# Two entangling layers kept on VectorE, and four of eight weighted products on GpSimd

## The diff under test

VectorE computes the cross products (`gate_r`) and the sum of squares (`gate_m`) of the second and third layer itself, and GpSimd's part of them is gone. GpSimd makes the weighted products 1, 3, 5 and 7, VectorE 0, 2, 4 and 6. The orders of the pieces are written anew on all four engines.

```diff
-DVE_A_STEPS = 15
+DVE_A_STEPS = 21
...
-POOL_ORDER = "B1C1A1C1D1B1C1A2C1A4"
-ACT_ORDER = "B3D1B1A1C2B1D1B1C1B1A1B2D1B10A1C1B6A1B4A1B1C1B13"
-PE_ORDER = "D1B4D2B1A2B1D1B1D1B2C2B1C1B3C1B2C1B5C1B2C1B1C1B4C1B2C1B6"
-DVE_ORDER = "C1B1C1B1C1A1B1C1A1C1B1C1D1A1C1D1C1B1A1B2C1B2D1B1D1C1D1C1D1B1C1B1C1B1C1B1C1B1D1C5D2A1C3B1A2B1D1C1B1A1B1A2C1A1C1B1A1D1A1C1A1C1A1D1B1A2C2A2B2A1C1"
+POOL_ORDER = "B1A1C2B1D1C1A1C1A1C2"
+ACT_ORDER = "B4D1C1A1C1B1C1B1D1B1A1B6D1B2A1B5C1B5A1B2A1B1C1B15"
+PE_ORDER = "B1D1B3D2B1A2B2D1B1D1C2B2C1B3C1B7C1B2C3B5C1B2C1B6"
+DVE_ORDER = "C1B1C1B1C1A1B1C1B1C1A1C1A1C1D1C1B1C1B2D1B2C1B1C2D1C1A1C1B1C1B1C1B2C2B1C2D3A1D1C2A2B1D2C1B1A1B1C1A1B1A3D1A3B1A2C1A2B1A1D1A2C1A1C1A2C1B1D1A1B1C1"
...
+        ON_POOL = (1, 3, 5, 7)
...
                 yield from L(v.tensor_tensor(gate_p[:, :, :, :], st[:, :, :, HD:E],
                                   c_diag[:, l, :, 0:GW].unsqueeze(2).broadcast_to([P, 2, 4, GW]), ALU.mult))
-                v.wait_ge(S("a_cross"), 2 * b + l)
+                for c in range(2):
+                    yield from L(v.tensor_tensor(gate_r[:, c, :, :], st[:, 1 - c, :, HD:E],
+                                                 c_cross[:, l, 0:GW].unsqueeze(1).broadcast_to([P, 4, GW]), ALU.mult))
                 yield from L(v.tensor_tensor(g8(gate_p), g8(gate_p), g8(gate_r), ALU.add))
-                v.wait_ge(S("a_ctrl"), 2 * b + l)
+                v.wait_ge(S("a_m"), 3 * b + 1 + l)
+                yield from L(v.tensor_tensor(gate_m[:, :, :], gate_sq[:, 0, :, :], gate_sq[:, 1, :, :], ALU.add))
...
-        ON_POOL = (3, 7)
...
-            for l in range(1, DEPTH):
-                g.wait_ge(S("a_state"), 3 * b + 1 + l)
-                for c in range(2):
-                    ins = g.tensor_tensor(gate_r[:, c, :, :], st[:, 1 - c, :, HD:E],
-                                          c_cross[:, l, 0:GW].unsqueeze(1).broadcast_to([P, 4, GW]), ALU.mult)
-                ins.then_inc(S("a_cross"), 1)
-                yield
-                g.wait_ge(S("a_m"), 3 * b + 1 + l)
-                g.tensor_tensor(gate_m[:, :, :], gate_sq[:, 0, :, :], gate_sq[:, 1, :, :], ALU.add).then_inc(S("a_ctrl"), 1)
-                yield
...
             for n, k in enumerate(ON_POOL):
                 g.wait_ge(S("a_amps"), b + 1)
-                g.wait_ge(S("a_wsum"), 8 * b + k - NWP + 1)
+                if k >= NWP:
+                    g.wait_ge(S("a_wsum"), 8 * b + k - NWP + 1)
                 weighted(g, k // NC, k % NC).then_inc(S("a_wpool"), 1)
```

More of the change, by code:

```diff
@@ L526, in vector_a @@
             if not (isinstance(b, int) and b == 0):
-                v.wait_ge(S("a_wprod"), 6 * b)
-                v.wait_ge(S("a_wpool"), 2 * b)
+                v.wait_ge(S("a_wprod"), (8 - len(ON_POOL)) * b)
+                v.wait_ge(S("a_wpool"), len(ON_POOL) * b)
             v.tensor_tensor(v_enc[:, :, :].rearrange("p t (i d) -> p t i d", d=HD), q4[:, :, 16:24, :],
@@ L638, in gpsimd_a @@
                 yield
-            st = state[:, :, :, :, :].rearrange("p c t k n -> p c (t k) n")
-            for l in range(1, DEPTH):
-                g.wait_ge(S("a_state"), 3 * b + 1 + l)
-                for c in range(2):
-                    ins = g.tensor_tensor(gate_r[:, c, :, :], st[:, 1 - c, :, HD:E],
-                                          c_cross[:, l, 0:GW].unsqueeze(1).broadcast_to([P, 4, GW]), ALU.mult)
-                ins.then_inc(S("a_cross"), 1)
-                yield
-                g.wait_ge(S("a_m"), 3 * b + 1 + l)
-                g.tensor_tensor(gate_m[:, :, :], gate_sq[:, 0, :, :], gate_sq[:, 1, :, :], ALU.add).then_inc(S("a_ctrl"), 1)
-                yield
         def gpsimd_c(g, b):
@@ L718, in tensor_c @@
                     if k in ON_POOL:
-                        pe.wait_ge(S("a_wpool"), 2 * b + k // NC + 1)
+                        pe.wait_ge(S("a_wpool"), len(ON_POOL) * b + ON_POOL.index(k) + 1)
                     else:
-                        pe.wait_ge(S("a_wprod"), 6 * b + k - k // NC + 1)
+                        pe.wait_ge(S("a_wprod"), (8 - len(ON_POOL)) * b + sum(q not in ON_POOL for q in range(k + 1)))
                     for j in range(NH):
```

## What the kernel has to compute

```python
def _entangle(state, gates):
    for depth in range(DEPTH):                      # 3 layers
        s1, s2 = state[:, :, :-1], state[:, :, 1:]
        ctrl = jnp.abs(s1) ** 2
        rot = cos_t * s2 + sin_t * jnp.exp(1j * phi) * jnp.conj(s2)
        new = ctrl * rot + (1.0 - ctrl) * s2
        state = jnp.concatenate([new, state[:, :, -1:]], axis=2)
    return state
...
for c in range(CIRCUITS):                           # 4 circuits
    ...
    weighted = jnp.einsum('bsij,bsjd->bsid', w.astype(jnp.complex64), vq)
    co = weighted * coh
```

## The kernel as it stood

| | before |
|---|---|
| median of 3 runs | 2792.42 us (2790.89 to 2793.44) |
| the profiled execution: time, span | 2796.17 us, 2794.3 us |
| TensorE matmul busy | 2148.8 us (77%) |
| VectorE busy | 2051.9 us (73%) |
| ScalarE busy | 1180.4 us (42%) |
| GpSimd busy | 1114.3 us (40%) |
| mean granted TensorE clock | 0.842 of full speed |

### Its profile

The page is one execution under the profiler, slowest core; times in us unless marked ns, Lnnn a source line. Parts: engine busy times, 40 slices in busy tenths (PEclk is TensorE's granted clock), DMA queues, the critical chain, the costliest instruction groups (busy, mean ns, idle before and its releaser), DMA issues.

```text
span 2794.3 us, 45115 instructions
## 1 busy us (share of the span) xinstructions
PE 2148.8 (77%) x15198; PEld 1639.1 (59%) x15198; DVE 2051.9 (73%) x3930; ACT 1180.4 (42%) x2701; POOL 1114.3 (40%) x654
## 2 busy tenths in 40 slices
PE   1388888878788888888888888888888882487699
PEld 0366666656666666666666666666666651265477
DVE  4888888888888888888888888888888735020221
ACT  1144444444444444444444444444444440123132
POOL 2444444444444444444444444444444203512400
PEclk9878888898988888888888888888888775698799
DMA  3000000000000000000000000000000001110210
GB/s 82 4 5 9 8 8 8 8 9 8 9 8 8 9 8 8 8 8 8 8 8 8 8 8 8 8 8 8 8 8 6 6 5 35 37 44 18 60 30 23
DMA packets 64162, 39.32 MB, mean 14 GB/s; under 512 B 8951, under 2 KB 60033, under 8 KB 64130
## 3 DMA queue, kind: packets, MB, share of 16 engines
q1 hardware_dynamic: 53840, 26.30, 3.3%
q0 software_dynamic: 4096, 8.40, 1.1%
q10 hardware_dynamic: 6194, 4.21, 0.6%
HBM read 26.31 MB, written 12.58 MB: 14 GB/s over the span
## 4 chain that ended last, share of the span: by engine, by line
PE 43%; DVE 16%; issue 14%; POOL 14%; ACT 9%; another core or an unknown queue 1%; ACTq 1%; DVEq 1%; DMA 0%; POOLq 0%
PE pa L723 5%; POOL arena L636 5%; PE pb L980 5%; POOL arena L644 4%; PE pd L1230 4%; PE pa L1240 4%; PE pa L732 4%; PE pc L990 2%; PE pd L935 2%; ACT arena L892 2%; DVE arena L616 2%; PE pc L942 2%; PE pd L936 2%; POOL arena L616 2%; DVE arena L785 2%
## 5 line engine op out<-in xcount | busy, mean ns | idle before, releaser
L723 PE MATMUL pa<-ident,arena 128*128 128x128 f32 x4096 | 557.0, 296 | 59.3 <-DVE arena L616 59.3
L723 PEld LDWEIGHTS pa<-ident,arena 128*128 128x128 f32 x4096 | 525.2, 209 | 101.2 <-DVE arena L616 71.1
L980 PE MATMUL pb<-ident,arena 128*128 128x128 f32 x1536 | 301.5, 311 | 129.2 <-ACT arena L892 128.1
L892 ACT ACTIVATE arena<-pb 128x384 f32<-128x384 f32 x512 | 251.8, 492 | 296.0 <-PE pb L980 288.9
L980 PEld LDWEIGHTS pb<-ident,arena 128*128 128x128 f32 x1536 | 196.6, 158 | 207.7 <-ACT arena L885 134.5
L644 POOL TENSOR_TENSOR arena<-state,c_cross 128x448 f32<-128x448 f32 x128 | 225.4, 1781 | 196.7 <-DVE state L517 126.2
L884 ACT ACTIVATE arena<-pd,arena 128x128 f32<-128x128 f32 x512 | 188.6, 368 | 234.1 <-DVE arena L785 228.7
L616 POOL TENSOR_TENSOR arena<-arena 128x1024 f32<-128x1024 f32 x64 | 131.8, 2059 | 381.7 <-PE pa L723 381.7
L636 POOL TENSOR_TENSOR arena<-arena,neg_half 128x32 f32<-128x32 f32 x64 | 267.4, 4197 | 11.8 <-DVE arena L484 8.1
L616 DVE TENSOR_TENSOR arena<-arena 128x1024 f32<-128x1024 f32 x192 | 230.5, 1229 | 42.4 <-ACT arena L690 36.6
L1179 DVE TENSOR_TENSOR arena<-pa,arena 128x512 f32<-128x512 f32 x32 | 22.1, 692 | 322.1 <-PE pa L1240 250.7
(11 more groups left out here) (243 smaller groups left out, 4518.2 us busy)
## 6 DMA issues: line engine op xcount, KB each, us to landing
x_land<-in_L_attn_query SPq DMA_DIRECT2D x32, 128.0 KB, 2.1
arena<-in_L_attn_query SPq DMA_DIRECT2D x32, 128.0 KB, 2.1
x_scratch<-x SPq DMA_DIRECT2D x32, 128.0 KB, 1.8
xn_scratch<-xn_d SPq DMA_DIRECT2D x32, 128.0 KB, 1.8
arena<-x_scratch SPq DMA_DIRECT2D x16, 256.0 KB
out_x<-arena SPq DMA_DIRECT2D x16, 256.0 KB, 2.4
w<-in_L_ffn_W ACTq DMA_DIRECT2D x1, 2048.0 KB
arena<-xn_scratch,arena POOLq DMA_INDIRECT x128
```

The costliest lines, as they stand in the source:

```text
L723: mm = pe.matmul(pa[:, t, c * P:c * P + P], wprod[:, k % NWP, j * 128:j * 128 + 128], ident[:, :], start=(j == 0), stop=(j == NH - 1))
L892: act.activation(p_t[:, s % 8, :], pb[:, 0:384], ACT.Copy).then_inc(S("b_pt"), 1)
L980: mm = pe.transpose(pb[:, j * P:j * P + P], p_raw[:, s % 3, j * P:j * P + P], ident[:, :])
```

## On the chip

New time over old: 1.0047, so close to no change.

The changed kernel takes 2800.65 us (median of 10 runs, 2798.38 to 2807.45) against 2789.62 us before (10 runs, 2779.70 to 2793.44). The ratio on record is 1.0047, with a 95% interval of 1.0033 to 1.0061 (the two medians alone give 1.0040): slower by about half a per cent, where 2750 us had been forecast. Its profiled execution took 2805.86 us with a span of 2804.1 us.

A forecast was written before the change was run, and what follows sets the result against it. VectorE, with only 8 us idle in a 68.27 us period, was taken as the nearest bound. Half of its 2.5 us gain was counted lost, leaving about 1.3 us over 33 periods, some 43 us: 2750 us, range 2695 to 2805.

The forecast's parts named there:

- VectorE's stream loses 2.5 us a period: On VectorE: 3.76 us of added work, less 2.43 us of products removed and 3.84 us of waits and holds returned.
- the hand-over as such is a wash: Second and third layer: 3.76 us of new VectorE work against 3.84 us returned at the addition L513.
- Two more products cost 1 to 2 us a period, half of the gain: GpSimd's two added products hold up VectorE operations starting beside them; half counted lost, leaving about 1.3 us a period.
- The first power starts some 3 us earlier: On GpSimd: the 5.44 us power gating the state no longer follows a product that waited for TensorE.
- The way to the slower side: GpSimd's third and fourth products come behind powers, TensorE waits; 1 us more a period gives 2825 us; slower: chance 0.22.

The follow-up runs named there:

- the hand-over alone: Kernel before, its orders kept, with cross products and sum of squares moved to VectorE, products 3 and 7 still on GpSimd: 2789.92 us, ratio 1.0004.
- both halves with the orders of before: Kernel before with cross products and sum of squares on VectorE and products 1, 3, 5, 7 on GpSimd, pieces put into its orders: 2895.11 us, ratio 1.0368.
- The products alone: Kernel before with products 1, 3, 5 and 7 on GpSimd, cross products still there, pieces put into its orders: 2909.83 us, ratio 1.0429.

## Review

### Why the prediction was wrong

The main cause: a product of 128 by 1024 words on GpSimd and a VectorE operation that reads two SBUF tiles, or a normalisation by tensor_scalar, don't run side by side. The later one stands still until the other is done, up to 2 us for one product. Two more products on GpSimd brought as much of this as the change saved on VectorE, so that nothing was gained. With each GpSimd product replaced in the loop by a power that lasts as long and doesn't hold VectorE up, the changed kernel took 2645.13 us instead of 2800.65, and the kernel before 2745.02 instead of 2789.62:

| | with the products | products replaced | difference |
|---|---|---|---|
| before (2 on GpSimd) | 2789.62 us | 2745.02 us | 45 us |
| changed (4 on GpSimd) | 2800.65 us | 2645.13 us | 156 us |
| change | +11 us | -100 us | +111 us |

The kernel before with its products replaced had two kinds of period, 68.20 us at a granted clock of 0.82 and 64.86 us at 0.87, so its 45 us, and with it the 100 and the 111 us, also hold what its slower periods cost. The regular periods of the four kernels, leaving out those slower ones, give the cleaner account:

| one regular period | with the products | products replaced | difference |
|---|---|---|---|
| before | 68.27 us | 64.86 us | 3.4 us |
| changed | 68.36 us | 62.80 us | 5.6 us |
| change | +0.1 us | -2.1 us | +2.2 us |

The clock doesn't make the 5.6 us: the changed kernel's period was 68.36 us at a mean granted clock of 0.93 and at 0.85, and with the products replaced it was 62.80 us at 0.95 and 62.83 us at 0.86. Other periods of that last run took up to 63.5 us, so the last line of the table is an estimate, good to about half a microsecond.

Point by point:

- "VectorE's stream loses 2.5 us a period" was right in the main. Without the products on GpSimd the change, its new orders included, gained some 2.1 us in a regular period, a little less than was forecast. The forecast that the hand-over as such is a wash (3.76 us of new work for 3.84 us of waits and holds) held too: with the hand-over alone the kernel took 2789.92 us.
- "Two more products cost 1 to 2 us a period, half of the gain" (about 1.2 us went into the sum) is the step that failed, by its size. The holds of the changed kernel cost some 2.2 us more in a regular period than those of the kernel before, the whole of the gain, and 111 us or 3.4 us a period when the slower periods of the comparison are counted too. The estimate took one hold as 0.9 us, from the one place where it had been read, the addition at L513. But that one was held by a 448-word operation of 1.13 us. A product lasts 2.04 us, and the kernel before showed its price: a tensor_scalar on 48 words that took 1.70 us, and a 448-word product that took 2.33 us for 0.63 of work. Neither row had been looked at for this.
- A hold also doesn't end with the operation that is held, which the forecast left out. In the changed kernel GpSimd's first product starts 0.15 us after VectorE's pair that writes xn_d, and the pair then takes 2.30 us instead of 0.60. TensorE, whose order is fixed, waits 2.70 us for it. VectorE later waits 2.86 us for TensorE to read a product buffer. With that pair moved ahead in VectorE's order both waits vanished and the kernel took 2780.31 us, but other operations were held in its stead (the write of the state 2.50 us instead of 1.83), so that this one collision is worth 20 us and not 156.
- "The first power starts some 3 us earlier" was right in direction. It started 5.6 us after the products could begin (1257.78 to 1263.37) instead of 7.1 (1254.27 to 1261.37). With the products replaced it was 3.9 us (1301.59 to 1305.47), the full 3 us: the rest was lost because GpSimd waited 3.51 us for VectorE, which stood behind the held pair. The write of the state behind it was then held by GpSimd's second product and ended 13.6 us after that point instead of 13.3. The head start was lost at the next collision.
- The way to the slower side was named as GpSimd's products coming late behind the powers, so that TensorE waits. In the changed kernel TensorE's sums hardly waited for GpSimd (6.0 us in the whole run). That way showed in the old orders: both halves with the orders of before took 2895.11 us, and TensorE's sums waited 29.2 us for GpSimd between 1000 and 1800 us alone. Against that run the new orders are worth 94 us, and with it the change is 3.7% slower than the kernel before. Which of their moves does it was not tried.

The products alone, in the old orders and with the cross products still on GpSimd, cost 121 us (2909.83 us), and the hand-over alone cost 1 us, so the loss lies in the half with the products.

The Trainium skill, page "SBUF — State Buffer", section "Who interferes with whom", says that GpSimd's only read and write port is VectorE's second pair. By that section, a VectorE instruction with two SBUF inputs contends for it with a GpSimd instruction that reads SBUF, and a tensor_scalar can do so in its two-port mode. Of that mode the section says that whoever issues first keeps the pair for its whole instruction: "the other fully blocks (not throttle)". The traces agree for GpSimd's products: the 0.60 us pair of xn_d that started beside a product ended at 1259.93 us, the product at 1259.86. The section also says that issue order decides who blocks. That agrees too: where VectorE's addition started 0.02 us before GpSimd's product, the addition took its own 1.09 us and the product 2.97 us instead of 2.04. That tensor_reduce never contends on Trainium2, as the section also says, agrees as well: in the changed kernel a reduction of 2048 words took 2.23 us beside GpSimd products and 2.28 us with GpSimd idle. For GpSimd's power, which reads SBUF too, the traces don't agree with the section: a two-input VectorE product kept its 1.21 us wholly inside a power, as the last section shows, and the measurement decides.

What stays open is why the kernel before, with its products replaced, had slower periods at the lower clock, and how the 11 us are made up beyond the regular periods: 3 us come from those, another 3 us from irregular periods, and 5.4 us from the stretch behind the last state, whose cause was not looked for.

### What to carry to other kernels

Before work is moved from VectorE to GpSimd to run beside it, look in the timeline at what VectorE does while GpSimd works, and compare the mean time of each of these operations with that of its twin of the same shape elsewhere; the excess is the price of a hold. It goes by the GpSimd operation and not by the VectorE one: 48 words were held for 1.5 us. A busy share that counts held time as work hides this: VectorE was busy 61.60 us a period, of which 5.2 us were holds. Place GpSimd's long elementwise operations beside reductions and beside VectorE's own waits, and look again after each move: here, moving one piece away from a collision put another in its place.

### What the runs showed of the hardware

In these traces GpSimd's power didn't hold VectorE up. In the kernel before, a 1024-word product of VectorE ran in 1.21 us wholly inside a power of 5.43 us:

```profile
1261.37 5.43 POOL L636 TENSOR_TENSOR arena<-arena,neg_half 128x32 f32<-128x32 f32 x1
...
1262.21 1.21 DVE L616 TENSOR_TENSOR arena<-arena 128x1024 f32<-128x1024 f32 x1
```

The stand-ins bear it out: four powers of 2.38 us a period left VectorE's held operations at their own length, four products of 2.28 us cost them 5.2 us. That made the power a way to price the holds with the GpSimd time kept. It doesn't hold the other way: with the products replaced, GpSimd's stand-in of 2.11 us took 2.92 us when VectorE's 896-word addition of 1.09 us started 0.14 us ahead of it. Whether the power spares VectorE because it reads few words (11 to 32 a partition, against 1024) or because of what it computes isn't shown, since GpSimd ran no power of many words and no other operation of few words beside them.
